# Second expert layer of a gated cross-attention stack: from every expert for every token to tiles of one expert's tokens

## The chip, the cores and the metric

The kernel runs on one core of one Trainium2 chip. The metric is the device time of one execution in microseconds (us); three runs of the kernel before took 1169.19, 1170.04 and 1170.63, median 1170.04. The core has five engines with queues of their own: PE (TensorE, products; its weight loads are shown apart as PEld), DVE (VectorE), ACT (ScalarE), POOL (GpSimd) and SP (SyncE, which here only starts DMAs). They wait for each other on semaphores.

## The reference, cut to what matters

There are 2048 tokens (32 sequences of 64) of 256 values in f32. Two layers follow each other, each with a gated cross-attention and a gated layer of experts:

```python
x = x + tanh(g_xattn[0]) * attention0(layernorm(x), ctx)
x = x + tanh(g_ffn[0])   * experts0(layernorm(x))        # 64 experts, 8 per token, and a shared one
x = x + tanh(g_xattn[1]) * attention1(layernorm(x), ctx, itok)
x = x + tanh(g_ffn[1])   * experts1(layernorm(x))        # 8 experts, 2 per token, and a shared one
```

The last line is what is changed most. With `xf` of 2048x256, `w1[e]` of 256x176 and `w2[e]` of 176x256:

```python
shared = silu(xf @ w_shared1) @ w_shared2
probs = softmax(xf @ w_router)                 # 2048 x 8
top_p, top_i = top_k(probs, 2); top_p /= sum(top_p)
comb = zeros((T, 8)); comb[t, top_i[t]] = top_p[t]
routed = sum(comb[:, e:e+1] * (silu(xf @ w1[e]) @ w2[e]) for e in range(8))
out = shared + routed
```

So the reference computes every expert for every token and weighs all but two with zero.

## The kernel before, in words

The tokens lie in `NT` = 16 tiles of `P` = 128. The program is a row of stages with a barrier of all engines between them: the input norm, first attention, routing, the first expert layer (`experts`), the second attention (`layer1_attention`) and the second expert layer (`layer1_experts`). In each stage every engine has its own program, written out by hand, and the order of its instructions is the order of that text. An f32 product appears in the trace as two instructions with a weight load each; a transpose is one product with the identity matrix.

**`experts` (first expert layer, not changed, read as a pattern).** For each of the 64 experts POOL gathers 128 rows with an indirect DMA (L1268). PE turns them (L1281), multiplies them by the gate and up weights, 176 columns wide (L1293), turns the inner rows (L1301) and multiplies them by the down weights (L1310). Work on neighbouring experts is interleaved.

**`layer1_attention`.** One step per tile of 128 tokens, and several tiles are in work at once. For tile t, PE's step does `front(t+1)` (L1749 and L1757: queries, then the products with the keys at L1766 and L1772), `turn_probs(t)` (L1790), `turn_scores(t+1)` (L1779), `weigh(t)` (L1800), `turn_x(t+2)` (L1734), and `project_out(t)` (L1808) with `latent(t+2)` (L1740) between its halves. ACT copies the turned scores and probabilities out of PSUM (`back` holds the copies of both the probabilities and the weighed values `u`) and takes exponents. DVE's step adds up the eight expert rows of a token (`combine`, L1997 to L2013), four before the `scores` (L2040, L2042) and four after, then sums (L2051). POOL subtracts the maxima (`less`, L1936), gathers the eight expert rows of tile t+4 (L1928) around it, and divides (`divided`, L1945). SP loads what each tile needs (L1695 to L1707) after a `preload` (L144) of the constants of the last stage, six DMAs, `w1` and `w2` of 1664 KB each among them.

**`layer1_experts`.** The nine experts (eight and the shared one) of 176 inner values are laid side by side as 1584 rows, padded to `MT` = 13 blocks of 128. `Normalise` (L805 to L818) takes statistics of all 16 tiles on DVE, one square root on ACT, and then normalises. PE turns the tiles (L844), and when all are turned makes the logits (L2147). For each of `NB` = 4 groups of 512 tokens, `up` (L2157) makes 13 blocks of 128x512, ACT takes the silu (L2212), `spread_shares` (L2165) makes the weight of each inner row and token by a small product, DVE multiplies (L2278), and `down` (L2174) sums the 13 blocks for each tile of 128 tokens. DVE adds the result to the residual `x3_all` (L2286) and ACT starts the store (L2216). The weights of the two best experts come from a chain of DVE operations on the logits (L2242 to L2271), beside the first group's up products. PE works on the up blocks of the next group before it does the down products of this one.

## Time and profile before

| | |
|---|---|
| median of 3 runs | 1170.04 us |
| profiled execution | 1176.09 us, span 1174.2 us |
| PE busy | 969.0 us (83%), 6552 instructions |
| DVE busy | 699.0 us (60%) |
| ACT busy | 472.1 us (40%) |
| POOL busy | 446.2 us (38%) |
| mean granted clock of PE | 0.915 of 2.4 GHz |

A busy share is a mean over stages with different limits; a stage is to be read by itself. Engine names with a q (SPq, ACTq) are the sequencers that start DMAs. "PEclk" is the clock granted to PE as a share of 2.4 GHz. A number in square brackets with an arrow is the idle time of the engine ahead of an instruction and what ended it.

### The profile page before, as it was taken

How to read it: one execution, taken by the hardware profiler on the slowest of the kernel's cores; microseconds unless marked ns; L12 is line 12 of the kernel's file. 1: busy time of each engine (PE TensorE's matmuls, PEld its weight loads, DVE VectorE, ACT ScalarE, POOL GpSimd, SP SyncE). 2: the span in 40 equal slices, each digit the busy share in tenths (PEclk: the TensorE clock that was granted, in tenths of full speed). 3: DMA queues.
4: the chain of work that ended last, by engine and by line, in shares of the span. 5: the costliest groups of instructions: out<-in, count | busy, mean ns of one | idle time of the engine just before them, and what ended most of it. 6: DMA issues, size and time to landing. Idle time of an engine off the chain costs nothing. (4 is left out here: it accounts for less than half of the span.)

```text
span 1174.2 us, 21193 instructions
## 1 busy us (share of the span) xinstructions
PE 969.0 (83%) x6552; PEld 609.6 (52%) x6552; DVE 699.0 (60%) x1581; ACT 472.1 (40%) x928; POOL 446.2 (38%) x591
## 2 busy tenths in 40 slices
PE   1588888888886787499925789999999598999998
PEld 1244444444434443389823567677667363465577
DVE  5478878778865676657744677777775524212210
ACT  1056666666674312156611345455545232211100
POOL 0644544545400102188836677777752100000000
PEclk9979999999997957689956989999999788999999
DMA  4601010010000222789945334444430000000001
GB/s 137 233 15 35 21 37 25 31 32 23 20 21 14 69 72 79 201 264 339 331 123 180 126 81 88 86 89 88 83 62 6 0 1 0 1 18 0 18 1 36
DMA packets 80406, 90.53 MB, mean 77 GB/s; under 512 B 20284, under 2 KB 73301, under 8 KB 79861
## 3 DMA queue, kind: packets, MB, share of 16 engines
q1 hardware_dynamic: 57493, 51.95, 14.3%
q0 software_dynamic: 9216, 25.18, 9.5%
q10 hardware_dynamic: 13632, 12.59, 3.2%
q8 instruction: 35, 0.57, 0.2%
q14 instruction: 30, 0.25, 0.1%
HBM read 67.85 MB, written 19.47 MB: 74 GB/s over the span
## 5 line engine op out<-in xcount | busy, mean ns | idle before, releaser
L714 DVE TENSOR_REDUCE a_top<-a_mx 128x2 f32<-128x512 f32 x256 | 170.2, 683 | 46.2 <-PE a_mx L480 44.6
L634 ACT ACTIVATE a_prob<-a_sc 128x512 f32<-128x512 f32 x256 | 151.4, 602 | 100.7 <-PE a_sc L489 100.1
L1928 POOL DMA_INDIRECT b_rows<-d_y,b_ix x128 | 134.4, 1050 | 57.8 <-issue 37.1
L489 PE MATMUL a_sc<-a_qkT 50*128 50x256 bf16 x512 | 95.6, 279 | 15.3 <-DVE a_top L714 12.9
L480 PE MATMUL a_mx<-a_qkT 48*128 48x256 bf16 x512 | 98.5, 286 | 11.3 <-DVE a_qkT L706 8.3
L2157 PE MATMUL f_ph<-f_xT,constants 128*128 128x512 f32 x208 | 104.7, 636 | 0.8 <-ACT f_hT L2212 0.8
L2174 PE MATMUL f_po<-constants,f_hT 128*128 128x256 f32 x416 | 90.9, 379 | 0.0
L2212 ACT ACTIVATE f_hT<-f_ph 128x512 f32<-128x512 f32 x52 | 30.9, 597 | 146.2 <-PE f_ph L2157 146.2
L2174 PEld LDWEIGHTS f_po<-constants,f_hT 128*128 128x128 f32 x416 | 78.5, 189 | 11.9 <-issue 0.7
L542 PE MATMUL a_pv<-a_prob,a_va 128*32 128x256 f32 x1024 | 79.2, 393 | 2.5 <-ACT a_prob L634 0.8
L1757 PE MATMUL b_pb<-b_qc,constants 96*128 96x128 f32 x512 | 68.7, 291 | 9.1 <-DVE b_qr L2029 5.4
L1808 PE MATMUL b_pd<-bp,b_u 128*128 128x256 f32 x256 | 63.5, 394 | 13.3 <-ACT b_u L1890 13.3
L2278 DVE TENSOR_TENSOR f_hT<-f_hT,f_pw 128x512 f32<-128x512 f32 x52 | 35.3, 688 | 64.7 <-ACT f_hT L2212 63.8
L1268 POOL DMA_INDIRECT e_x<-d_xn,e_ids x64 | 66.5, 1040 | 10.8 <-POOL e_ids L1260 10.5
L1757 PEld LDWEIGHTS b_pb<-b_qc,constants 96*128 96x128 f32 x512 | 63.1, 201 | 12.6 <-DVE b_qr L2029 8.1
L489 PEld LDWEIGHTS a_sc<-a_qkT 50*128 50x128 bf16 x512 | 30.1, 95 | 69.9 <-DVE a_top L714 24.6
L356 POOL TENSOR_TENSOR a_ra<-a_qkv,c_cos 128x256 f32<-128x256 f32 x16 | 11.6, 726 | 133.3 <-DVE a_qkv L701 133.3
L2157 PEld LDWEIGHTS f_ph<-f_xT,constants 128*128 128x128 f32 x208 | 38.0, 198 | 42.9 <-issue 41.2
L1808 PEld LDWEIGHTS b_pd<-bp,b_u 128*128 128x128 f32 x256 | 47.5, 195 | 23.9 <-ACT b_u L1890 18.4
L2286 DVE SCALAR_TENSOR_TENSOR f_y<-f_po,f_tg,x_all 128x256 f32<-128x256 f32 x16 | 7.7, 484 | 81.4 <-PE f_po L2174 81.4
L1936 POOL TENSOR_TENSOR b_s<-b_s,b_top 128x512 f32<-128x512 f32 x32 | 34.4, 1078 | 51.7 <-DVE b_top L2042 51.6
L2029 DVE TENSOR_TENSOR b_qr<-b_pb,constants 128x512 f32<-128x512 f32 x64 | 43.9, 690 | 16.3 <-PE b_pb L1757 14.8
(271 smaller groups left out, 1967.9 us busy)
## 6 DMA issues: line engine op xcount, KB each, us to landing
e_gu<-in_gu SPq DMA_DIRECT2D x48, 176.0 KB
d_y<-e_y ACTq DMA_DIRECT2D x64, 128.0 KB
e_dn<-in_dn SPq DMA_DIRECT2D x48, 88.0 KB
constants<-in_w SPq DMA_DIRECT2D x2, 1664.0 KB
ahead_gu<-in_gu SPq DMA_DIRECT2D x16, 176.0 KB
ln_x<-in_x SPq DMA_DIRECT2D x4, 512.0 KB, 5.1
a_xn<-x_all SPq DMA_DIRECT2D x16, 128.0 KB
a_cx<-in_ctx SPq DMA_DIRECT2D x16, 128.0 KB, 2.2
```

The lines of the kernel that those rows point to most:

```text
L480: mm = pe.matmul(mx[h % 2][:, c, :], t[rows, 0, h // 2, c, :], t[rows, 1, h // 2, :, :], start=True, stop=True)
L489: mm = pe.matmul(sc[h % 2][:, c, :], t[rows, 1, h // 2, c, :], t[rows, 0, h // 2, :, :], start=True, stop=True)
L542: mm = pe.matmul(pv[g % 2][32 * j:32 * j + 32, 0, :], va[tl.par][:, c, h, :], prob[h % NPROB][:, c, :], start=(c == 0), stop=(c == 1), ski ...
L634: act.activation(prob[h % NPROB][:], sc[h % 2][:], ACT.Exp, scale=float(HD0) ** -0.5).then_inc(exp_done, 1)
L714: dve.tensor_reduce(top[tl.par][:, h // 2, h % 2, :], mx[h % 2][:], AX.X, ALU.max).then_inc(max_done, 1)
L1268: pool.indirect_dma_start(x[e.par][:], None, xn2, bass.IndirectOffsetOnAxis(ap=ids[e.par][:, 0:1], axis=0), bounds_check=T - 1, oob_is_err ...
L1757: mm = pe.matmul(pb[f % 2][:, j, :], wqr[:, 4 * f + j, :], qc[:], start=True, stop=True)
L1808: mm = pe.matmul(out, u[:, hp].rearrange("p b q -> p (b q)"), bp[:, hp, :], start=(hp == 0), stop=(hp == HP - 1))
L1928: pool.indirect_dma_start(rows[tl.par][:, k, :], None, y_in, bass.IndirectOffsetOnAxis(ap=ix[tl.par][:, k:k + 1], axis=0), bounds_check=NO ...
L2029: dve.tensor_tensor(qr[:, 4 * f:4 * f + 4, :].rearrange("p h (b q) -> p (h b) q", q=S), pb[f % 2][:].rearrange("p h (b q) -> p (h b) q", q=S),
L2157: mm = pe.matmul(ph[(b.par * MT + m) % 2][:], w1[:, c, m * P:(m + 1) * P], xT[:, c, tokens], start=(c == 0), stop=(c == KC - 1))
L2174: mm = pe.matmul(po[j % 2][:], hT[b.par][:, m, j * P:(j + 1) * P], w2[:, m, :], start=(m == 0), stop=(m == MT - 1))
```

## The change

In the second expert layer each token's two best experts are found, each of the 4096 pairs of token and expert gets a slot, and the slots of one expert fill whole tiles of 128. `ROWS1` = 39 tiles are always run. The tile's expert number is read on PE into a register (`value_load`), and the weights of the products are taken at an address worked out from it. The steps of the new stage are:

1. Statistics and normalising go in four quarters; each pair of turned tiles is followed by the logits of the pair before it (`logits_of`). SP stores the normalised rows to DRAM.
2. DVE marks the best and second-best expert of each token; PE counts, for each token and expert, the earlier tokens of that expert (`positions`); DVE works out each pair's slot and two one-hots of it; POOL multiplies one of them by the token number; PE multiplies the two one-hots (`spread`), which gives the token of each slot. Beside it PE makes the shared expert's up products (`shared_up`), and then its down products (`shared_down`), which DVE adds to the residual.
3. For each of the 39 tiles POOL gathers 128 token rows, PE turns them (`turn_rows`), multiplies them by `w1` of the tile's expert, 176 columns (`up`), ACT takes the silu, PE turns the result (`turn_inner`) and multiplies it by `w2` (`down`), DVE copies it out and SP stores it by slot.
4. When all is stored, POOL fetches for each of the 16 token tiles the rows of the first and of the second expert, 32 indirect DMAs (`fetch`), and DVE adds them, weighed, to the residual; ACT stores in quarters.

`w2` is now laid out by expert in 18 parts (`down_weights`) and comes in 32 DMAs; with eight other constants 40 DMAs stand in the second attention's preload. In the second attention the products with the keys are taken out of `front` as `products` and follow `turn_probs`, `weigh` comes before `turn_scores`, ACT follows that order, and DVE does all of `combine` before the scores.

```diff
@@ layer1_attention, PE @@
                     mm.then_inc(qr_mm, 1)
+
+            def products(tl):
                 held.wait_ge(k_in[tl.par], tl.half * 32 + 32)
...
                 turn_probs(tl)
                 if ahead:
+                    products(tl.plus(1))
+                weigh(tl)
+                if ahead:
                     turn_scores(tl.plus(1))
-                weigh(tl)
@@ ACT @@
+                turned_probs(tl)
                 if ahead:
                     raw_scores(tl.plus(1))
-                back(tl)
+                weighed(tl)
@@ DVE @@
                 if tl.before(3):
-                    combine(tl.plus(3), range(0, 4))
+                    combine(tl.plus(3), range(K0))
                 if tl.before(1):
                     scores(tl.plus(1))
-                if tl.before(3):
-                    combine(tl.plus(3), range(4, K0))
-                if tl.before(1):
                     sums(tl.plus(1))
@@ layer1_experts @@
+ROWS1 = -(-(TOP1 * T + E1 * (P - 1)) // P)
+if (TOP1 * T + E1 * (P - 1)) % P:
+    ROWS1 -= 1
+NGX, NGY = 16, 8
...
+        def _(pool):
...
+            def gather(j):
+                if j >= NGX:
+                    pool.wait_ge(r_turned, j - NGX + 1)
+                pool.indirect_dma_start(x[j % NGX][:], None, xn_rows,
+                                        bass.IndirectOffsetOnAxis(ap=from_u[:, j:j + 1], axis=0),
+                                        bounds_check=T - 1, oob_is_err=False).then_inc(x_in[j % NGX], 16)
...
+            for j in range(N1):
+                gather(j)
+            for j in range(N1 - NGY, N1):
+                pool.wait_ge(y_sent[j % NGY], sent(j)[1])
+            for t in range(NT):
+                for k in range(2):
+                    fetch(k, t)
...
+        def _(pe):
...
+            for s in range(2):
+                shared_up(s)
+            positions()
+            for s in range(2, 8):
+                shared_up(s)
+            spread()
             for t in range(NT):
+                shared_down(t)
...
+            def up(j, e):
+                pe.wait_ge(rT_done, j + 1)
...
+                for c in range(KC):
+                    mm = pe.matmul(ph[j % 2][:, 0:I1], rT[j % 2][:, c, :], w1[:, c, bass.ds(e * I1, I1)],
                                    start=(c == 0), stop=(c == KC - 1))
...
+            pe.wait_ge(whose_done, 1)
+            expert_of = {}
+            for s in range(-2, N1 + 1):
+                if s + 2 < N1:
+                    expert_of[s + 2] = pe.value_load(whose_u[0:1, s + 2:s + 3], min_val=0, max_val=E1 - 1)
+                    turn_rows(s + 2)
+                if 0 <= s + 1 < N1:
+                    up(s + 1, expert_of[s + 1])
+                if 0 <= s < N1:
+                    turn_inner(s)
+                if s >= 1:
+                    down(s - 1, expert_of[s - 1])
...
@@ DVE, the chain between the counts and the tokens of the slots @@
+            link(dve.tensor_tensor(high[:], spot[:], low[:], ALU.subtract))
+            wide = [P, 2 * NT, N1]
+            dve.tensor_tensor(onehigh[:], tens[:].unsqueeze(1).to_broadcast(wide),
+                              high[:].unsqueeze(2).to_broadcast(wide), ALU.is_equal).then_inc(onehigh_done, 1)
+            for k in range(2):
+                tl = slice(k * NT, (k + 1) * NT)
+                dve.tensor_tensor(onelow[:, tl], iota[:].unsqueeze(1).to_broadcast([P, NT, P]),
+                                  low[:, tl].unsqueeze(2).to_broadcast([P, NT, P]), ALU.is_equal
+                                  ).then_inc(onelow_done, 1)
```

## Rows read from the trace of the kernel before

**Rows 1.** Chain that ended last, its shares of the span by line.

```profile
by line: PE f_ph L2157 8.4%; PE f_po L2174 7.7%; PE f_pw L2165 1.3%; PE f_po L2147 0.9%; PE f_turn L844 0.5%; DVE f_stats L810 0.4%; DVE f_hT L2278 0.4%; issue 0.1%; ACT f_xT L850 0.1%; DVE f_shareT L2271 0.1%; ACT L805 0.1%; ACT L2221 0.1%
```

**Rows 2.** Busy us by stretch: length, PE, PEld, DVE, ACT, POOL, PEclk, DMA share, GB/s.

```profile
502.00:589.00 87.00, 86.66 (x552) 78.03 (x553) 62.71 (x166) 53.63 (x184) 72.83 (x116) 0.97 0.96 313
926.00:1174.20 248.20, 228.57 (x788) 137.02 (x788) 65.91 (x139) 41.39 (x67) 0.00 (x0) 0.94 0.03 9
```

**Rows 3.** Groups of the last stage: shapes, count, busy us, mean ns, idle before.

```profile
L2157 PE MATMUL f_ph<-f_xT,constants 128*128 128x512 f32 x208 | 104.7, 636 | 0.8 <-ACT f_hT L2212 0.8
L2174 PE MATMUL f_po<-constants,f_hT 128*128 128x256 f32 x416 | 90.9, 379 | 0.0
```

**Rows 4.** Start of the last stage in order of time: start us, us, engine.

```profile
926.96 5.32 DVE L810 BATCH_NORM_STATS2 f_stats<-x_all 128x6 f32<-128x256 f32 x16
...
943.46 10.15 PE L2147 MATMUL f_po<-constants,f_xT 128*128 128x8 f32 x64 [0.68 <-ACT f_xT L850]
...
953.72 0.29 DVE L2242 COPY f_logit<-f_po 128x128 f32<-128x128 f32 x1 [13.10 <-PE f_po L2147]
```

**Rows 5.** A one-hot in the routing stage, a group of the whole span.

```profile
L1142 DVE TENSOR_TENSOR r_onec<-constants,r_cpos 128x1024 f16<-128x1024 f32 x16 | 19.5, 1217 | 0.0
```

**Rows 6.** One tile of the first expert layer, PE in order of time.

```profile
510.54 0.38 PE L1281 MATMUL e_pt<-c_ident,e_x 128*128 128x128 f32 x2
510.75 0.76 PE L1293 MATMUL e_pg<-e_gu,e_xT 128*128 128x176 f32 x4
511.35 0.60 PE L1310 MATMUL e_py<-e_dn,e_hT 88*128 88x256 f32 x2
511.79 0.27 PE L1301 MATMUL e_ph<-c_ident,e_h 128*88 128x128 f32 x1
511.90 0.27 PE L1281 MATMUL e_pt<-c_ident,e_x 128*128 128x128 f32 x1
```

**Rows 7.** From issue to landing of the small load at L1695.

```profile
DMA to landing us min/median/max: 1.5/2.1/3.8
```

**Rows 8.** Sixteenth gather of the second attention and its first reader.

```profile
627.51 1.00 POOL L1928 DMA_INDIRECT b_rows<-d_y,b_ix  x1 [0.30 <-issue]
...
630.35 0.48 DVE L1997 SCALAR_TENSOR_TENSOR b_moe<-b_rows,wk,b_x_old 128x256 f32<-128x256 f32 x1 [5.34 <-DMA b_rows<-d_y,b_ix]
```

**Rows 9.** The last store's issue, in order of time.

```profile
1170.27 0.38 ACTq L2216 DMA_DIRECT2D out<-f_y  x1
```

**Rows 10.** A period of the second attention: PE, then DVE, then POOL.

```profile
764.64 1.95 PE L1749 MATMUL b_pb<-b_qc,aw 96*128 96x128 f32 x16
...
770.51 1.09 PE L1766 MATMUL b_pc<-b_qn,b_krT 64*64 64x512 f32 x8
...
773.39 1.09 PE L1790 MATMUL b_pd<-c_ident,b_p 128*128 128x128 f32 x8
...
777.55 1.99 PE L1808 MATMUL b_pd<-bp,b_u 128*128 128x256 f32 x8 [0.78 <-ACT b_u L1890]
...
781.54 1.95 PE L1749 MATMUL b_pb<-b_qc,aw 96*128 96x128 f32 x16
...
775.16 0.69 DVE L2040 TENSOR_TENSOR b_s<-b_pb,b_mask 128x512 f32<-128x512 f32 x1 [1.47 <-PE b_pb L1779]
...
777.80 2.45 DVE L1997 SCALAR_TENSOR_TENSOR b_moe<-b_rows,wk,b_moe 128x256 f32<-128x256 f32 x4
...
781.78 0.18 DVE L2013 BATCH_NORM_AGGREGATE b_mv<-b_stats 128x2 f32<-128x6 f32 x1
...
783.59 1.04 POOL L1945 TENSOR_TENSOR b_p<-b_e,b_total 128x512 f32<-128x512 f32 x1 [0.59 <-DVE b_total L2054]
```

**Rows 11.** End of SP's preload, the next load, and POOL's gather after it.

```profile
639.51 0.90 SPq L144 DMA_DIRECT2D constants<-in_w  x2
652.93 0.33 SPq L1695 DMA_DIRECT2D b_ix<-d_idx  x1
...
656.66 1.04 POOL L1928 DMA_INDIRECT b_rows<-d_y,b_ix  x1
```

More of the change, by code:

```diff
@@ L2133, in layer1_experts @@
-        down_mm, y_done = gs("f_down_mm"), gs("f_y")
-        stored = [gs(f"f_stored{i}") for i in range(2)]
+        rev = sb("rev", [P, E1])
+        hits = sb("hits", [P, E1 * 2])
+        tens = sb("tens", [P, N1])
+        tok_1 = sb("tok_1", [P, NT])
+        best = sb("best", [P, 2, NT])
+        same, word = sb("same", [P, NT, E1]), sb("word", [P, NT, E1])
+        mark = sb("mark", [P, NT])
+        less = sb("less", [P, NT, E1])
+        pick = sb("pick", [P, 2, NT, E1])
+        selb = sb("selb", [P, NT + 1, E1], BF16)
@@ L2178, in step @@
-            def step(b, ahead=True):
-                if ahead:
-                    for m in range(MT):
-                        up(b.plus(1), m)
-                        spread_shares(b.plus(1), m)
-                down(b)
-            for m in range(MT):
-                up(Tile(0, 0), m)
-            pe.wait_ge(parts_done, 1)
-            for n in range(2):
-                for j in range(8):
-                    mm = pe.transpose(pw[n][0:32, :].bitcast(BF16)[:, j * P:(j + 1) * P], parts[:, 8 * n + j, :],
-                                      identb[:])
-                mm.then_inc(share_mm, 1)
@@ new lines, in positions @@
+            def positions():
+                pe.wait_ge(sel_done, 2)
+                pe.matmul(pos[:], earlier[:], selb[:], start=True, stop=False, skip_group_check=True)
+                for t in range(NT):
+                    after = NT - t
+                    mm = pe.matmul(pos[:, t + 1:NT + 1, :], onesb[:],
+                                   selb[:, t, :].unsqueeze(1).to_broadcast([P, after, E1]), start=False,
+                                   stop=(t == NT - 1), skip_group_check=True)
+                mm.then_inc(pos_done, 1)
@@ new lines, in down @@
+            def down(j, e):
+                pe.wait_ge(hT_done, j + 1)
+                if j >= 2:
+                    pe.wait_ge(y_done, j - 1)
+                else:
+                    pe.wait_ge(sh_out, NT)
+                for m in range(2):
+                    mm = pe.matmul(po[j % 2][:, 0:D], hT[j % 2][:, m, :],
+                                   w2[:, bass.ds(e * 2 + m, 1), :].rearrange("p o d -> p (o d)"), start=(m == 0),
+                                   stop=(m == 1))
+                mm.then_inc(down_done, 1)
@@ L2230, in _ @@
+            act.wait_ge(gap_done, 1)
+            act.activation(gap[:], gap[:], ACT.Exp).then_inc(exp_done, 1)
+            for q in range(NG):
+                act.wait_ge(summed, GT * (q + 1))
+                act.dma_start(out[q * GT * P:(q + 1) * GT * P, :].rearrange("(t p) d -> p t d", p=P),
+                              x3_all[:, GT * q:GT * (q + 1), :]).then_inc(stored, 16)
+            act.wait_ge(stored, 16 * NG)
         @block.vector
@@ new lines, in _ @@
+            statistics(1)
+            normalise(0)
+            statistics(2)
+            normalise(1)
+            statistics(3)
+            normalise(2)
+            normalise(3)
+            dve.memset(selb[:, NT, :], 0.0).then_inc(sel_done, 1)
+            for i in range(2):
+                dve.memset(h[i][:, I1:2 * P], 0.0)
+            dve.tensor_scalar(rev[:], iota[:, 0:E1], -1.0, float(E1), ALU.mult, ALU.add)
+            dve.tensor_scalar(hits[:], iota[:, 0:2 * E1], float(P), None, ALU.mult)
@@ new lines, in _ @@
+            dve.tensor_tensor(selb[:, 0:NT, :], pick[:, 0], pick[:, 1], ALU.add).then_inc(sel_done, 1)
+            dve.wait_ge(pos_done, 1)
+            most = [P, E1, 2 * E1]
+            link(dve.tensor_tensor(over[:], pos[:, NT, :].unsqueeze(2).to_broadcast(most),
+                                   hits[:].unsqueeze(1).to_broadcast(most), ALU.is_gt))
+            link(dve.tensor_reduce(tiles[:], over[:], AX.X, ALU.add))
+            link(dve.tensor_tensor(lower[:], tiles[:].unsqueeze(1).to_broadcast([P, E1, E1]), below[:], ALU.mult))
```

419 lines of the change are left out of this document (288 added, 131 removed).

## The prediction

> **What bounds the kernel now.** I read the page from the top, then the busy time by stretches, then the groups of the last stage, then that stage's first 27 us in order of time. The profiled execution took 1176.1 us (span 1174.2), 6.1 above the median of the runs shown, 1170.04; the sum is made on the first and the difference goes to the second. The chain that ended last runs through TensorE (PE) in the last stage [rows 1], and the stretches say why: from 926 to the end PE is busy 228.6 of 248.2 us at a granted clock of 0.94, nothing else above 66 us [rows 2]. Two groups are most of it: every expert's up product for every token, 208 instructions, 104.7 us, and every expert's down product, 416, 90.9 us [rows 3]. An f32 product with a full tile shows as two instructions, each loading its weights; one of 256 columns costs 0.2185 us (90.9 / 416), one of 512 costs 0.50. The stage lasts from 926.96 to 1174.2, 247.2 us. So here a product not made is time, as long as what replaces it keeps PE busy.
>
> **The last stage, step by step.** Each token uses 2 of 8 experts. The change groups tokens by expert in 39 tiles of 128 slots and pays for that with a longer front, a loop on registers, and a fetch at the end.
>
> Front: statistics, normalising, transposes and logits took 26.6 us (926.96 to 953.6), with the transposes waiting for the whole norm and the logits for all transposes [rows 4]. In quarters, VectorE (DVE) has the same 13 us of work, PE follows behind it, and the last transposes and logits stick out: I take 20 us; bounds 16 (PE only pays the last pair) and 24.
> Selection: 12 linked DVE operations on 128x128 at 0.29 [rows 4] plus a link of about 0.04, 4 us; 17 small products, 1.5 to 2. At 26 us.
> Placing: ten linked small operations, 2.8 us; the one-hot of 32x39 is 1248 elements and the two of 16x128 are 2048 each, at 1.217 us per 1024 [rows 5]: 1.5 + 4.8. POOL's two products of 624 elements run beside these. The 32 products of a one-hot are no dearer than the logits' 0.16 each (10.15 / 64 [rows 4]), so the last 16, which alone come after, take at most 2.5 us; they have half as many weight loads as f32 products, and I take 1. At 36 us. The shared up product, 32 instructions of 0.50, 16 us, stands in PE's queue beside this chain and is hidden; the chain is the longer one. If it had no such cover, it would cost its 16 us.
> Shared down: 64 instructions of 0.2185, 14.0 us, PE's own; with a stall at its third tile, to 51 us. The first gathers leave at 37 us and land under it.
>
> Loop: a tile of the first expert layer is nearly the same work: two transposes, four instructions of 176 columns, two of 256, one transpose, in 1.36 us from one start to the next (510.54 to 511.90), PE never idle [rows 6]. From the starts: 0.21 for two transposes, 0.60 for four up instructions, 0.44 for two down ones, 0.11 for a transpose. The new tile has four transposes (0.43), four up (0.60), four down (0.87): 1.88 us, rounded. ACT has two copies or silus (some 0.75 us), DVE two copies (0.84), SP a store, POOL a gather at 1.30 us (below), sixteen ahead; all are below 1.88. Unlike before, PE's sequencer must read the tile's expert number from SBUF, and form addresses from it; register loads are not in the trace. Bounds of the load: nothing, when it runs while queued products keep PE busy, P = 1.88 us; and a DMA's whole way from issue to landing, median 2.1 us [rows 7], fully exposed, P = 3.98. All that a tile waits for is made one step earlier, so the sequencer may run ahead; I take P = 2.1 us, near the lower end, the products hiding most of it. Filling and emptying add 3.5. The loop: 39 x 2.1 + 3.5 = 85.4.
> The Trainium skill, "Runtime: NRT & Kernel Launch", section "Instruction fetch mechanics", gives some 200 ns a register for such loads from HBM, and in "The launch sequence" 1.3 us for a few; no row here shows one. By the first, P is 1.88 to 2.1; by the second, an estimate, about 2.7, and the loop 109 us.
>
> End: the 32 fetches wait for the last stored tile, so nothing covers them. Last product to first fetch: a DVE copy, an issue, a landing, 2.8 us. An indirect DMA costs POOL 1.00 and 0.30 before the next; the first add began 1.84 us after the last one's end (628.51 to 630.35) [rows 8]. 32 x 1.30 = 41.6; 1.84; an add and its wait 0.6; and from the last store's issue to the end 3.9 us (1170.27 to 1174.2) [rows 9]. Sum 50.7 us, PE idle. If the indirect DMAs were 1.0 apart it would be 41.
>
> The stage: 51 + 85.4 + 50.7 = 187.1 us in place of 247.2, a gain of 60.1.
>
> **Second attention.** A period of PE is 16.9 us (764.64 to 781.54), with one idle piece, 0.78, before L1808, which waits for the copies of u [rows 10]. In the new order the turned scores stand between the weighing and this wait, and cover it: 16.1 us. But DVE now does all eight parts of `combine` before the scores. Its idle 1.47 us before the scores is too short for the moved half (777.80 to 781.96, 4.2 us), so the scores start 2.8 us later than in this trace, and the chain scores, maxima, POOL's subtraction, three gathers, division ends that much later, while PE asks for the probabilities 2.9 us earlier, ahead of the products. The division ended at 785.63 (two of 1.02 from 783.59), and the old order asked at 773.39 + 16.9 = 790.3, 4.7 us of slack. Without the 0.59 in which POOL waited for the totals, the division ends 788.0 (17.5 after the start of L1766 at 770.51), and PE may use its second half 0.47 after its first: the period p solves p = 16.1 + (17.1 - p), 16.6 us. Gain 0.25 to 0.3 over some 14 periods: 3.5 us. Bounds: 11 gained (16.1 holds) and 4 lost (half a microsecond more in that chain, p = 17.2).
> On SP, the preload ahead of its loop goes from 6 DMAs to 40 (8 constants and 32 pieces of w2). At 0.47 apart the 34 more last 16 us, from 640.4 to 656.4; the load of the fifth tile's indices was issued at 652.93 and POOL used it at 656.66, in a ramp where POOL goes from gather to gather [rows 11]. It lands about 658.5: 2 us lost (0 to 4). The loads for w2 are long done when used.
>
> **Sum.** -60.1 - 3.5 + 2 = -61.6: 1114.5 us on the profiled execution, and 6.1 less on the median: 1108 us.
>
> **Rivals.**
> A. The sequencer is the bound. Layer 0's tile shows 22 matrix instructions and their waits in at most 1.36 us, so 24 in at most 1.48; with a blocking load at the shortest landing, 1.5 us [rows 7], P = 3.0. Then 105.2 (51 + 3.5 + 50.7) + 117 = 222.2, and the kernel is at 1144. For it: a load is in program order and no row shows one hidden. Against: 1.36 was PE's bound, not the sequencer's, and a load within the core should be shorter than a DMA.
> B. Slower. The load does not overlap at all: PE drains its queue before each, 1.88 + 2.1 = 3.98 a tile. The stage takes 105.2 + 155.2 = 260.4 us, and the kernel is at 1182. It decides from P = 3.68, where 39 P eats the gain and the 1.5 of attention. For it: all other work in the loop hangs on PE. Against: nothing that the load needs comes from this loop, and every dependency is a step old. A granted clock at its lower level (1.2 GHz) would give the same: 1.88 doubles to 3.76. The layer 0 tiles ran at 0.97 over 87 us with the same mixture [rows 2].
> C. Attention turns slower, p = 17.2, by the DVE order alone, with the loop as forecast: 1116. Inside the range.
> That the change doesn't do what it says is out: the tile count is fixed at 39, 4992 slots against 2048 x 8 expert rows, whatever the routing.
>
> **How the numbers follow.** Forecast 0.62 (P below 2.4, C within it as 0.1), A 0.27 (P 2.4 to 3.5), B 0.06, and 0.05 for the front or end being off by more than 15 us in either direction. The time is the forecast's, 1108. Its lower end: P = 1.88 (-8.6), attention at 16.1 (-7.5), front 4 shorter: 1088; I take 1086. The upper end holds most of A: 1150. Faster by over 0.2% (2.3 us, about what a measurement of this kernel can tell from no change): 0.93, that is all but B and a sliver of A; same 0.02; slower 0.05.
>
> **What would show it.** In the trace after: the start-to-start of the tile's first transpose, near 2.1 us (1.9: the load is hidden; 3: A; 4: B), with PE's idle pieces at the load; logits done about 20 us into the stage, the loop beginning about 51; 32 fetches at 1.30 us with PE silent, 50 us to the end; in attention a period of 16.6 us with no wait before L1808 and a short one before L1790; POOL's first gather in its loop 2 us late. I am wrong if the loop's period is over 2.4, or if PE's clock falls in it, or if the stage is not near 187 us.

## The result, and the profile after

The changed kernel takes 1102.22 us (median of 4 runs, 1098.27 to 1105.24) against 1170.34 of the kernel before on the same chip: ratio 0.9409, interval 0.937 to 0.9448. A second set, on another chip, gave 0.9414 (0.9392 to 0.9435). The forecast was 1108, range 1086 to 1150.

The page of the changed kernel: busy us, share of the span, instructions; then the granted clock of PE in 40 slices of the span.

```profile
PE 863.2 (78%) x6472; PEld 580.3 (53%) x6473; DVE 705.5 (64%) x1666; ACT 472.5 (43%) x964; POOL 525.2 (48%) x664
PEclk9979999999999695667998578999999996899965
```

PE lost 106 us of work and POOL gained 79. But the span fell by only 74 us, as PE now stands idle for the last 52 us, nearly all of the last two slices. The last stage by stretches (length, PE, PEld, DVE, ACT, POOL, PEclk, DMA share, GB/s), to be read against the second line of [rows 2]:

```profile
915.30:939.60 24.30, 19.88 (x96) 19.66 (x97) 12.89 (x60) 8.33 (x15) 0.00 (x0) 0.52 0.25 87
939.60:958.00 18.40, 17.86 (x84) 8.79 (x85) 13.48 (x27) 4.78 (x8) 6.45 (x2) 0.90 0.00 1
958.00:973.00 15.00, 14.26 (x66) 10.81 (x64) 8.71 (x23) 0.00 (x0) 10.69 (x11) 1.00 0.31 82
973.00:1048.60 75.60, 75.30 (x468) 67.53 (x466) 33.14 (x79) 28.40 (x80) 28.27 (x29) 1.00 0.40 117
1048.60:1100.50 51.90, 0.03 (x1) 0.00 (x0) 15.30 (x37) 0.00 (x0) 32.26 (x32) 0.54 0.42 127
```

The 247.2 us of before are now 185.2: logits, choosing and placing, shared down products, the loop over 39 tiles, the fetch at the end. The first stretch has a mean granted clock of 0.52, the fourth has PE busy to 0.3 us, and in the fifth PE is idle while POOL issues fetches and DVE adds what they bring. The two groups of [rows 3], 196 us, are gone; their place is taken by the groups of the loop, of which the down product is this one (busy us, mean ns, idle before):

```profile
L2370 PE MATMUL f_po<-constants,f_hT 128*128 x156 | 40.2, 380 | 0.0
```

The loop in order of time (start us, us, engine):

```profile
995.19 0.38 PE L2339 MATMUL f_turn<-c_ident,f_x 128*128 128x128 f32 x2
995.40 0.76 PE L2349 MATMUL f_ph<-constants,f_rT 128*128 x4
996.00 0.38 PE L2360 MATMUL f_pt<-c_ident,f_h 128*128 128x128 f32 x2
996.22 1.03 PE L2370 MATMUL f_po<-constants,f_hT 128*128 x4
997.09 0.38 PE L2339 MATMUL f_turn<-c_ident,f_x 128*128 128x128 f32 x2
```

This tile takes 1.90 us from start to start, and no line has idle time in brackets; from the first to the last of the 39 results the mean is 1.855 us a tile. In the same loop stand the register loads of the expert number, the operation that no row of before showed. PEldq is PE's sequencer; the columns are count, then ns at least, median and at most, then the first and last start:

```profile
L2379 PEldq TENSOR_LOAD <-f_whose_u x39: 296/302/497, 971.8 to 1041.0; - x39
L2379 PEldq FUSED_REGOPS  x39: 151/151/165, 972.4 to 1041.3; - x39
L2379 PEldq SEQ_ASSERT  x39: 18/18/32, 972.6 to 1041.5; - x39
```

Some 0.47 us of the sequencer a tile, while PE works on what was queued before. The front and the end of the stage in order of time:

```profile
939.92 0.29 DVE L2490 TENSOR_REDUCE f_best<-f_lg 128x16 f32<-128x128 f32 x1 [10.24 <-PE f_lg L2271]
...
950.67 6.45 POOL L2240 TENSOR_TENSOR f_val<-f_onehigh,f_tok 128x624 f16<-128x624 f16 x2 [44.30 <-DVE f_onehigh L2516]
...
957.17 0.57 PE L2321 MATMUL f_lg<-f_val,f_onelow 128*128 128x39 f16 x16 [0.54 <-POOL f_val L2240]
...
972.76 0.38 PE L2339 MATMUL f_turn<-c_ident,f_x 128*128 128x128 f32 x2
...
1051.64 1.00 POOL L2251 DMA_INDIRECT f_xn_all<-d_y,f_spot_u  x1 [37.16 <-DMA d_y<-f_y]
1052.94 1.00 POOL L2251 DMA_INDIRECT f_xT<-d_y,f_spot_u  x1 [0.30 <-issue]
...
1092.36 0.99 POOL L2251 DMA_INDIRECT f_xT<-d_y,f_spot_u  x1 [0.30 <-issue]
...
1094.33 1.67 DVE L2571 SCALAR_TENSOR_TENSOR x_all<-f_xT,f_share,x_all 128x256 f32<-128x256 f32 x4
```

Logits at +24.6 us from the start of the stage (915.32), DVE's one-hot at +35.2, PE's `spread` ends at +42.4, the loop begins at +57.4, 32 fetches follow at 1.30 us.

The second attention, PE in order of time, against [rows 10]:

```profile
772.90 1.95 PE L1749 MATMUL b_pb<-b_qc,aw 96*128 96x128 f32 x16
775.34 4.09 PE L1757 MATMUL b_pb<-b_qc,constants 96*128 96x128 f32 x32 [0.48 <-ACT b_qn L1867]
...
785.36 1.99 PE L1810 MATMUL b_pd<-bp,b_u 128*128 128x256 f32 x8
...
789.36 1.95 PE L1749 MATMUL b_pb<-b_qc,aw 96*128 96x128 f32 x16
```

This period is 16.5 us (789.36 - 772.90) where [rows 10] had 16.9. Rounds differ by some tenths: the nine from 706.73 to 856.30 last 16.62 on average, and the eight from 714.01 to 849.05 in the trace of before 16.88. The wait before the output product is gone, and another stands before the rotated queries: 3.9 us in the 100 from 750 to 850, where the old one took 4.7.

### The profile page after: what moved, and what is told of

Read it like the earlier page. It is cut to its first block and busy times, and to the rows that moved or that the text cites. A ratio compares the mean times of both kernels' runs of the same rounds, so it can differ in the third digit from the quotient of the medians.

```text
span 1100.5 us, 21917 instructions
## 1 busy us (share of the span) xinstructions
PE 863.2 (78%) x6472; PEld 580.3 (53%) x6473; DVE 705.5 (64%) x1666; ACT 472.5 (43%) x964; POOL 525.2 (48%) x664
## 5 line engine op out<-in xcount | busy, mean ns | idle before, releaser
L1936 POOL DMA_INDIRECT b_rows<-d_y,b_ix x128 | 137.5, 1074 | 53.1 <-issue 31.4
L1757 PE MATMUL b_pb<-b_qc,constants 96*128 96x128 f32 x512 | 71.4, 299 | 13.3 <-ACT b_qn L1867 8.3
L1757 PEld LDWEIGHTS b_pb<-b_qc,constants 96*128 96x128 f32 x512 | 66.1, 209 | 18.2 <-ACT b_qn L1867 10.7
L1810 PE MATMUL b_pd<-bp,b_u 128*128 128x256 f32 x256 | 61.9, 386 | 1.3 <-ACT b_u L1897 1.2
L1944 POOL TENSOR_TENSOR b_s<-b_s,b_top 128x512 f32<-128x512 f32 x32 | 33.5, 1046 | 56.9 <-DVE b_top L2050 56.8
L627 ACT COPY a_qkT<-a_ma 128x1024 bf16<-128x1024 bf16 x32 | 32.3, 1010 | 38.2 <-PE a_ma L437 38.2
L437 PE MATMUL a_ma<-c_identb,a_parts 128*128 128x128 bf16 x512 | 42.7, 232 | 6.5 <-POOL a_parts L383 6.5
L2246 POOL DMA_INDIRECT f_x<-d_xn,f_from_u x39 | 39.0, 999 | 18.4 <-issue 8.5
L437 PEld LDWEIGHTS a_ma<-c_identb,a_parts 128*128 128x128 bf16 x512 | 32.5, 103 | 21.5 <-issue 14.1
L480 PEld LDWEIGHTS a_mx<-a_qkT 48*128 48x128 bf16 x512 | 30.2, 95 | 22.6 <-issue 9.2
L2370 PE MATMUL f_po<-constants,f_hT 128*128 x156 | 40.2, 380 | 0.0
L2059 DVE TENSOR_REDUCE b_total<-b_e 128x8 f32<-128x512 f32 x32 | 21.3, 667 | 28.6 <-ACT b_e L1882 28.6
```

Source lines behind the costliest of these rows:

```text
L437: mm = pe.transpose(out[:, 2 * j + c, :], parts[tl.par][:, a, g:g + 2, :].rearrange("p h s -> p (h s)"), identb[:])
L480: mm = pe.matmul(mx[h % 2][:, c, :], t[rows, 0, h // 2, c, :], t[rows, 1, h // 2, :, :], start=True, stop=True)
L1757: mm = pe.matmul(pb[f % 2][:, j, :], wqr[:, 4 * f + j, :], qc[:], start=True, stop=True)
L1810: mm = pe.matmul(out, u[:, hp].rearrange("p b q -> p (b q)"), bp[:, hp, :], start=(hp == 0), stop=(hp == HP - 1))
L1936: pool.indirect_dma_start(rows[tl.par][:, k, :], None, y_in, bass.IndirectOffsetOnAxis(ap=ix[tl.par][:, k:k + 1], axis=0), bounds_check=NO ...
L2370: mm = pe.matmul(po[j % 2][:, 0:D], hT[j % 2][:, m, :], w2[:, bass.ds(e * 2 + m, 1), :].rearrange("p o d -> p (o d)"), start=(m == 0), sto ...
```

## The experiments

Several kernels here have the last stage of the changed kernel, some with one thing altered; `after` is the changed kernel, `after_again` the same once more on the chip of some of the others, and the rest are told of below. Their traces are best compared by its parts: the start of the stage (the memset of `eps` on DVE), the first turned tile (start of the loop), the last copy of a tile's result, the end.

| kernel | stage begins | to the loop | loop | end | stage |
|---|---|---|---|---|---|
| after | 915.3 | 57.5 | 75.9 | 51.8 | 185.2 |
| after_again | 920.6 | 57.5 | 76.0 | 52.1 | 185.6 |
| experts_only | 920.5 | 57.3 | 76.0 | 52.0 | 185.3 |
| fixed_expert | 916.2 | 58.6 | 75.0 | 51.8 | 185.4 |
| loads3 | 916.0 | 58.7 | 119.3 | 51.9 | 229.9 |
| loads6 | 913.7 | 60.3 | 195.9 | 51.7 | 307.9 |
| one_fetch | 920.8 | 57.6 | 75.9 | 30.7 | 164.2 |
| warm | 917.6 | 56.6 | 75.9 | 51.8 | 184.3 |
| wide_early | 918.8 | 56.9 | 75.9 | 51.8 | 184.6 |
| wide_fine | 916.7 | 57.2 | 75.9 | 51.8 | 184.9 |

The stage repeats to a few tenths, while its start moves by 7 us between kernels that are alike up to there (all but experts_only). So differences of 2 to 4 us between medians are at the limit of what these runs tell, and the parts of the stage say more.

**Which half of the change is worth what.** The attention functions of one kernel put into the other.

```diff
-def layer1_attention(...):      # the one of before
+def layer1_attention(...):      # the one of after; all else as before
```

> Before with the attention edits alone (order on PE and ACT, whole combine ahead of the scores on DVE); the last stage is the old one, and the four extra constant loads are not in. Theory: the attention stage is worth what it is shorter in the trace of after, 324.9 - 318.8 = 6.1 us, at 16 rounds of 0.3 to 0.4 us each: median 6 us under before, ratio 0.995. Rival 1 (the prediction's term, 3.5 us): ratio 0.997. Rival 2: the stage is shorter in that one profile by chance or by the stage ahead of it, and the edit does nothing: ratio 1.000. In the trace: period of a head pair 16.5 us (theory) against 16.9 (rival 2).

Measured: 1168.86 us, ratio 0.9966 (0.9945 to 0.9988), that is 4.0 us (1.4 to 6.4) under before. The prediction's 3.5 lies in that interval, close to its middle, and the 6.1 us that I read from two traces at its upper end. The stage by itself, from its first load to the start of the last stage, lasts 324.9 us in the trace of before, but 322.2 and 321.7 in two other kernels with its old order on PE (the DVE order alone, and experts_only), and 316.5 to 319.7 in the nine kernels below with both edits and the new last stage (322.2 in att_only, whose profiled execution was its slowest). So the 6.1 had the longest of the old ones in it.

```diff
-def layer1_attention(...):      # the one of after
+def layer1_attention(...):      # the one of before; all else as after
```

> After with the old attention order; the last stage and its loads are the new ones. Theory: the last stage alone is worth 247.2 - 185.2 = 62.0 us: 1108 us, ratio 0.947, and this and the attention edits add up to after's 68 us. The four extra loads and the longer SP chain in the attention stage cost nothing: the stage lasts 325 us as in before. Rival: the preload costs the 2 us that the prediction charged, and the stage lasts 327 us and the run 1110 us. A second rival: the attention edits give the last stage a different start (clock), and the two don't add up.

Measured: 1109.56 us, ratio 0.9479 (0.945 to 0.9508), 61.1 us under before; the stage lasts 185.3 us against 247.2, 61.9 less. The two parts make 65.1, both together 68.7 (66.2 to 71.2) and 69.2 in the two sets: they add up within the intervals. This kernel has all 34 further preload DMAs (40 for 6, not the four more that the expectations speak of) with the old order, and its attention stage takes no longer than before (321.7 us for 324.9; its L1749, the first line of each round, spans 271.8 us from first to last start, for 273.3), so the preload costs nothing that can be seen.

**What the register load costs.** It is repeated, its value unchanged.

```diff
-                    expert_of[s + 2] = pe.value_load(whose_u[0:1, s + 2:s + 3], ...)
+                    for again in range(3):      # 6 in loads6
+                        expert_of[s + 2] = pe.value_load(whose_u[0:1, s + 2:s + 3], ...)
```

> After with the register load of each tile's expert done three times in place of once; nothing else changes. One load takes 0.30 us (the load) + 0.15 (the register operations behind it) + 0.02 (the assertion) of PE's queue, from after's trace. Theory A: the queue runs ahead of the engine, which is busy 75.3 of 75.6 us, and has 1.9 us per tile: three loads (1.4 us) are still mostly hidden; loop 76 to 84 us, kernel 0 to 8 us over after. Rival: the load stands in line with the matmuls (each further one is paid in full): 2 x 0.47 x 39 = 37 us over after, 1139 us.

Measured: 1148.28 us, ratio 0.9806 (0.9773 to 0.984), 44.5 us over after (0.9414 x 1172.5 = 1103.8 on this chip).

> After with the register load of each tile's expert done six times in place of once. Theory A: the queue becomes the bound: six loads are 2.8 us of queue, with the rest of what the queue does for a tile some 3 to 3.6 us in place of 1.905: 39 x 1.1 to 1.7 = 43 to 66 us over after (1145 to 1168 us). Rival (each further load is paid in full from the first on): 5 x 0.47 x 39 = 92 us over after, 1194 us. Together with three loads: theory A has the two on a bent line, the rival on a straight one through after.

Measured: 1225.37 us, ratio 1.0464 (1.0433 to 1.0495), 121.6 us over after, slower than before.

Both are above what theory A allowed, and at first sight the rival's straight line: 45 us for two more, 122 for five. The trace of the kernel with three loads, PE in order of time:

```profile
1018.37 0.41 PE L2339 MATMUL f_turn<-c_ident,f_x 128*128 128x128 f32 x2 [0.82 <-issue]
1018.62 0.86 PE L2349 MATMUL f_ph<-constants,f_rT 128*128 x4
1019.31 0.38 PE L2360 MATMUL f_pt<-c_ident,f_h 128*128 128x128 f32 x2
1019.53 1.03 PE L2370 MATMUL f_po<-constants,f_hT 128*128 x4
1021.47 0.41 PE L2339 MATMUL f_turn<-c_ident,f_x 128*128 128x128 f32 x2 [0.90 <-issue]
```

PE stands idle by "issue", that is with nothing to wait for that the profile shows, ahead of the first instruction behind the loads, 31.5 us in all; the loop is 43.4 us longer. The time per tile (first to last copy of a result, 38 steps) is 1.855 us with one load, 2.853 with three, 4.708 with six. From three to six that is 0.62 a load, more than the 0.47 of its three rows; the rest of a tile is then 2.853 - 3 x 0.62 = 1.0 us of sequencer, and with one load 1.62. That is below PE's own 1.855. So the line can still be bent between one load and three, with only 0.24 us a tile to spare (PE's clock was 0.79 in the loop with six and 0.97 with three, which may make the 0.62 somewhat too high). What decides is no load at all. The next kernel leaves out the tile's own expert number, so most of its results are not the reference's.

```diff
-                    expert_of[s + 2] = pe.value_load(whose_u[0:1, s + 2:s + 3], ...)
+                    expert_of[s + 2] = (s + 2) // 5
```

> After without the register load: tile j takes the weights of expert j // 5, known when the program is built, so most tiles go through another expert's weights than their own; the number and form of all other instructions is the same. Bent line (a load takes 0.62 to 0.67 us of PE's queue, the rest of a tile 1.0 us, and PE's own work is 1.9 us; worked out from the trips of 2.9 us at three loads and 4.7 us at six): the single load is hidden, and the kernel runs as after, within 1 us. Straight line (45 us for two loads more, so 22 us for one): 22 us under after, loop 54 us in place of 76.

Measured: 1102.75 us, ratio 0.9405 (0.9389 to 0.9422), against 0.9414 (0.9392 to 0.9435) of the changed kernel beside it:

> The changed kernel once more, on the chip of the three kernels beside it, so that these are compared with it and not across chips. Ratio to before 0.94, as the first time (0.937 to 0.945).

So the first load is hidden and each further one is paid almost whole. The line is bent, as theory A has it, but at 1.4 loads; theory A's sizes fell, since the step per load was taken too low and the rest of the sequencer's work, 1.0 us a tile, was left out for three loads and put at 0.2 to 0.8 for six. With three loads the kernel is much what rival A of the prediction described: 2.85 us a tile and 1148 us measured, 3.0 and 1144 there.

**What the end costs.**

```diff
             for t in range(NT):
-                for k in range(2):
+                for k in range(1):
                     fetch(k, t)
...                                             # DVE's additions of them are left out in the same way
```

> After with the results of each token's second expert left out: neither their 16 fetches at the end nor the 16 additions. Theory: the tail is a row of 32 indirect fetches at 1.30 us each on POOL's queue with nothing beside it, so 16 fewer give back 16 x 1.30 = 20.8 us: 52 -> 31 us, kernel 1082 us. Rival: the tail is bound by what the transfers move or by the additions behind them, which overlap the fetches; then it gives back less, 10 us or under.

Measured: 1081.29 us, ratio 0.9222 (0.9201 to 0.9242): 22.5 us less than the changed kernel beside it (0.0192 x 1171.75). The end took 30.7 us in place of 51.8, 21.1 less, 16 x 1.30 = 20.8. So each fetch is paid in full, at the pitch of POOL's queue, and the additions left out with them save nothing that can be seen; the other 9.9 us of the 30.7, the wait for the stored tiles and what follows the last fetch, stay as they were (10.2 of 51.8).

**What holds the clock down at the front.** PE does nothing from 913.7 to 919.7, and the clock goes from 1.00 to 0.50 in that gap.

```diff
+            for i in range(60):
+                pe.matmul(ph[0][:, 0:P], onesb[:], onesb[:], start=True, stop=True)
             for f in range(NT // 2):
                 pe.wait_ge(xn_done, 2 * f + 2)
```

> After with 60 bf16 matmuls of 128x128 (no one reads their result) at the start of the last stage, where PE waits for the first normalised rows. In after's trace PE does nothing from 913.7 to 919.7 us, the granted clock falls from 1.00 to 0.50, and PE then takes 20 us for the transposes and logits at 0.50, until 943 us; in the prediction this term was 20 us and came to 24.6. Theory: the gap is what costs the clock. Filled, the clock stays up, the 20 us of transposes and logits shrink until VectorE's rows are the bound (normalised by 929.2 us, last logits some 2 us later): logits done at 931 to 933 in place of 939.7, and the kernel 6 to 9 us faster than after, 1095 us. Rival 1: the clock falls anyway (the fillers run at 0.50, take 6.4 us and delay the first transpose): 0 to 2 us slower. Rival 2: the clock stays, but the gain is given back behind it, as the counting on VectorE and the shared expert's matmuls set the start of the loop: under 2 us.

Measured: 1103.69 us, ratio 0.9407 (0.9383 to 0.9431), no different from after. PE in order of time, with the fillers (the 60 products that no one reads) in:

```profile
917.53 3.51 PE L2276 MATMUL f_ph<-constants 128*128 128x128 bf16 x60 [1.57 <-PEq L98]
921.97 1.31 PE L2283 MATMUL f_turn<-c_ident,f_xn_all 128*128 128x128 f32 x8 [0.92 <-DVE f_xn_all L2469]
923.30 1.16 PE L2271 MATMUL f_lg<-constants,f_xT 128*128 128x8 f32 x8
925.04 1.11 PE L2283 MATMUL f_turn<-c_ident,f_xn_all 128*128 128x128 f32 x4 [0.59 <-DVE f_xn_all L2469]
925.95 1.71 PE L2271 MATMUL f_lg<-constants,f_xT 128*128 128x8 f32 x8
```

Its stretches:

```profile
920.00:925.00 5.00, 3.51 (x35) 2.77 (x32) 4.79 (x23) 2.61 (x6) 0.00 (x0) 0.91 0.29 102
925.00:930.00 5.00, 4.96 (x25) 4.96 (x25) 4.17 (x17) 1.37 (x3) 0.00 (x0) 0.50 0.37 132
930.00:935.00 5.00, 5.00 (x26) 5.00 (x27) 1.51 (x11) 1.17 (x2) 0.00 (x0) 0.50 0.55 189
```

The clock stays up over the gap: the first eight logits take 1.16 us. Then it falls near 924.1, the next eight take 1.71, and it stays at 0.50 through stretches with no pause in them, until the 512-column products of the shared expert come. None of the three expectations had that. The stage begins its loop 0.9 us earlier, no more.

A pause of PE of 0.92 us lies before that fall and one of 0.59 just behind it (the next expectation has PE busy throughout, which is so only from 925.04 on), so this run alone does not clear idle time of it. The trace of the kernel before does. There 24 transposes begin at 936.14 with the clock at 0.50, and it rises at about 940.7, while nothing but transposes is made. The 64 logits follow in one row without a pause, from 943.46 to 953.61, and the clock falls among them:

```profile
943.46:947.00 3.54, 3.54 (x32) 3.54 (x32) 0.00 (x0) 1.25 (x1) 0.00 (x0) 1.00 0.00 0
947.00:948.00 1.00, 1.00 (x9) 1.00 (x8) 0.00 (x0) 0.00 (x0) 0.00 (x0) 0.76 0.00 0
948.00:953.60 5.60, 5.60 (x28) 5.60 (x27) 0.00 (x0) 0.00 (x0) 0.00 (x0) 0.50 0.00 0
```

So a fall needs no idle time here, and it came in the row of 8-column products, where the row of transposes had brought a rise. The next kernel puts 512-column products early; it is the same work in another order.

```diff
                 if f:
                     logits_of(f - 1)
+                if f in (2, 3):
+                    shared_up(f - 2)
...
-            for s in range(2):
+            for s in range(2, 4):
                 shared_up(s)
             positions()
-            for s in range(2, 8):
+            for s in range(4, 8):
```

> After with the shared expert's first two groups of matmuls (each two of 512 columns) among the transposes and logits of the last stage, behind the logits of pairs 1 and 2, in place of behind all logits; the same instructions in another order. With fillers ahead of the front the clock still fell to 0.50 at 924.5 us, with TensorE busy throughout on transposes and on logits of 8 columns, and it rose in both kernels (after 943 us) as soon as the 512-column matmuls came. Theory: it is the kind of matmul that holds the clock down, so wide ones among them raise it for pairs 3 to 7: the logits end no later than in after (24.6 us from the start of the stage) though 2 to 3.5 us of work come ahead of them, and the kernel is 1 to 4 us faster than after, 1101 us. Rival: the clock stays at 0.50 until the unbroken row of wide matmuls; logits end 3.5 us later, and the kernel is 2 to 3.5 us slower.

PE in order of time:

```profile
927.56 1.72 PE L2271 MATMUL f_lg<-constants,f_xT 128*128 128x8 f32 x8
929.13 3.43 PE L2281 MATMUL f_ph<-f_xT,constants 128*128 128x512 f32 x4
932.39 0.60 PE L2291 MATMUL f_turn<-c_ident,f_xn_all 128*128 128x128 f32 x4
932.83 0.96 PE L2271 MATMUL f_lg<-constants,f_xT 128*128 128x8 f32 x8
...
959.72 0.71 PE L2323 MATMUL f_lg<-f_val,f_onelow 128*128 128x39 f16 x16 [2.66 <-POOL f_val L2240]
960.27 14.99 PE L2304 MATMUL f_po<-constants,f_hs 128*128 128x256 f32 x61
```

As to the clock the theory held: behind the first wide products it is at its upper level, eight logits take 0.96 us in place of 1.72, and the logits end at +22.9 us from the start of the stage (941.62 - 918.75) in place of +24.6, with 5.4 us of other work done before them. As to the time it fell: 1106.42 us, ratio 0.9448 (0.9423 to 0.9474), not faster than after, and the stage is 0.6 us shorter, no more. Of the 1.7 us, 0.9 reach the start of POOL's products (+34.5 for +35.4), as the counts wait behind other wide products, which begin with the clock down again (0.50 from 943 to 945), and 0.5 reach the loop. The products moved ahead save nothing themselves: they were hidden beside the placing before, and PE now waits there, 2.66 us in the last line but one, for POOL's product, the slowest part of that chain.

**The end in finer pieces**, on top of that order: additions tile by tile, and the last four tiles stored as 2 + 1 + 1.

```diff
             for q in range(NG):
-                for k in range(2):
-                    for i in range(GT):
+                for i in range(GT):
+                    for k in range(2):
...
-            for q in range(NG):
-                act.wait_ge(summed, GT * (q + 1))
+            cuts = [0, 4, 8, 12, 14, 15, 16]
+            for a, b in zip(cuts, cuts[1:]):
+                act.wait_ge(summed, b)
```

> The same with a finer end: the additions of a token tile's two results follow each other (tile by tile in place of expert by expert in a group of four), and the last four tiles are stored as 2 + 1 + 1 in place of 4. In after's trace the last fetch is issued at 1092.36 us, four additions (1.67 us) come behind it from 1094.33, the store of 512 KB is issued at 1096.03 and the kernel ends at 1100.5. Theory: one addition and a store of 128 KB behind the last fetch, 1.2 us off the additions and 1 to 2 us off the store: 2 to 3 us faster than the kernel beside it. Rival: what follows the last fetch is latency, not size: the store takes as long (4.5 us from issue to the end), and only 1.2 us goes.

Measured: 1102.93 us, ratio 0.9408 (0.9388 to 0.9429). The median is 3.5 us under the kernel beside it, but the end of the stage is 51.8 us in both, as in after: the last addition began at 1096.57 us, 3.1 behind the issue of the last fetch (1093.49), and 4.5 us lie between its end and the end of the span. In after three of the four additions are made while the last fetch is still on its way (a fetch and its landing take 2.85 us in the chain that ended last). So the trace gives none of the expected gain, and the medians' difference is not explained by it; the start of the stage (916.7 and 918.8) moved by 2.1. No version here beats the changed kernel by more than can be told.

**Which attention edit counts.** The new order of PE and ACT, with DVE as before; then the reverse.

```diff
                 turn_probs(tl)
                 if ahead:
+                    products(tl.plus(1))
+                weigh(tl)
+                if ahead:
                     turn_scores(tl.plus(1))
-                weigh(tl)
...                                             # and ACT's copies in that order, as in the change
```

> Before with the new order of TensorE and ScalarE in the second attention alone (output matmuls in two halves around the next tile's latent, copies of the fold moved); VectorE's combine stays split in two around the scores. Both attention edits together measured 4.0 us (1.4 to 6.4). The prediction put the whole 3.5 us on the stall of TensorE ahead of the output matmuls (0.2 us of each 16.9 us round). Theory: this order is the one that counts: ratio 0.997, first to last L1749 of the stage 266 us as in the kernels with both edits (264 to 268) against 272 to 273 in those with neither. Rival: it needs the combine moved too (the exponents come late otherwise): ratio 1.000, 272 us.

(What the edit moves is what the diff shows; the output products in two halves around `latent`, of which this expectation speaks, are in the kernel before too.)

```diff
-                    combine(tl.plus(3), range(0, 4))
+                    combine(tl.plus(3), range(K0))
                 if tl.before(1):
                     scores(tl.plus(1))
-                if tl.before(3):
-                    combine(tl.plus(3), range(4, K0))
-                if tl.before(1):
                     sums(tl.plus(1))
```

> Before with VectorE's combine in one piece ahead of the scores alone. Theory: by itself it delays the scores by the half combine that now comes ahead of them and gains nothing: ratio 0.999 to 1.003, first to last L1749 272 us or more. Rival: it alone gives the 4 us (ratio 0.997, 266 us).

Measured: the PE and ACT order alone 1181.65 us, ratio 1.0082 (1.0063 to 1.0102), 9.6 us *slower* than before; the DVE order alone 1171.61, ratio 0.9992 (0.997 to 1.0013), nothing. Together they gave -4.0, on another chip. The first and last start of L1749 in the stage, one line for each kernel in the order before, PE and ACT order alone, DVE order alone:

```profile
L1749 PE MATMUL b_pb<-b_qc,aw x256: 272/275/582, 627.7 to 901.0; 96*128 96x128 f32 x128
```

```profile
L1749 PE MATMUL b_pb<-b_qc,aw x256: 272/275/581, 625.9 to 906.5; 96*128 96x128 f32 x128
```

```profile
L1749 PE MATMUL b_pb<-b_qc,aw x256: 272/275/582, 623.7 to 896.1; 96*128 96x128 f32 x128
```

273.3, 280.6 and 272.4 us; with the old attention and the new last stage 271.8; in the ten kernels with both edits 264.2 to 268.1. Where the order of PE alone loses its time, in its trace, PE and then DVE:

```profile
784.74 2.05 PE L1757 MATMUL b_pb<-b_qc,constants 96*128 96x128 f32 x16
788.11 2.05 PE L1757 MATMUL b_pb<-b_qc,constants 96*128 96x128 f32 x16 [1.32 <-DVE b_qr L2037]
...
781.25 2.45 DVE L2005 SCALAR_TENSOR_TENSOR b_moe<-b_rows,wk,b_moe 128x256 f32<-128x256 f32 x4
...
785.32 0.69 DVE L2059 TENSOR_REDUCE b_total<-b_e 128x8 f32<-128x512 f32 x1
...
787.37 1.28 DVE L2037 TENSOR_TENSOR b_qr<-b_pb,constants 128x512 f32<-128x512 f32 x2
```

PE's first rotated queries are made at 784.74, but DVE comes to them only at 787.37: ahead in its queue stand the second half of `combine` (2.45 us), what follows from it, and the sums. PE waits 1.32 us, 9.1 us in the 100 us from 750 to 850. In the kernel with both edits `combine` is done before the scores, in the time in which DVE has nothing to do anyway (3.51 and 2.67 us idle before the scores in two rounds of the kernel with PE's order alone), and this wait is not there.

## Why the prediction came out as it did

The time and most steps held; four terms were mis-sized and the roles in the attention stage were misread.

- **What bounds the kernel, and that a product not made is time**: held. The stage went from 247.2 to 185.2 us; predicted 187.1.
- **Front, 51 us**: measured 57.4. The logits came at +24.6, not +20 (bound 24). The step that failed is the durations: they were those of [rows 4], where the granted clock was 0.69 on average (926.96 to 953.6) and the logits' 0.16 us a mean of both levels, and this stretch ran at 0.52, a logit product at 0.21. Filling the idle gap did not mend it. In the kernel before the clock rose among transposes and fell in the unbroken row of logits; with the two in turn, pair by pair, it stayed down until 512-column products came.
- **Placing, 10 us**: from the counts (945.86) to the end of `spread` (957.7) 11.9 us. "POOL's two products of 624 elements run beside these" was right in kind and wrong in size: they took 6.45 us, ended last of the chain, and PE waited 0.54 us for them (2.66 in the kernel with the early wide products). [Rows 10] have POOL's f32 product of 512 elements at 1.04 us; by that, 1.3 each. They took 3.2 each, beside DVE's one-hots with two SBUF inputs (which ended at 956.02). The Trainium skill, "GPSIMD Engine Reference", section "Specifications", says that the two engines share their SBUF interface and contend when DVE has two SBUF inputs. The rows do not bear it out as the cause: the second product had DVE idle for its last 1.1 us and took 3.27 us, the first, with DVE at work throughout, 3.21, and it is the same to 0.01 us in all ten kernels with this stage. No run took DVE's work away whole or made the product in f32, so the cause stays open.
- **Shared expert hidden**: just so. PE was busy 17.86 of 18.4 us beside the choosing and placing: it was level with that chain, not behind it.
- **Loop, 39 x 2.1 + 3.5 = 85.4 us**: measured 75.9. P was 1.855, at the lower bound of 1.88, so the load cost nothing; the largest miss, 9.5 us. The term mis-sized is the 0.22 us a tile for a load not quite hidden. The margin that decided was in neither bound: the sequencer needs 1.0 us a tile without a load and 0.62 for each, 1.62 in sum against 1.855. Rivals A and B needed one load to cost what three or five do. Rival A also misread its row: the tile of [rows 6] has 9 products, 18 instructions with the weight loads and not 22, so by its own reasoning the 1.48 us would be 1.81 and P 3.3. The Trainium skill, "Runtime: NRT & Kernel Launch", section "Instruction fetch mechanics", has some 200 ns a register for loads from HBM, and by it the prediction put P at 1.88 to 2.1. The load, here from SBUF, took 302 ns, and what it added to the queue, with the register work behind it, was 620; P came at the bottom of that range because none of it was exposed.
- **End, 50.7 us**: 51.7 to 52.1 in the nine kernels with all fetches. The pitch of 1.30 us from [rows 8] held for all 32, and the kernel with half of them gave it back.
- **Attention, -3.5 us**: timed -4.0 (1.4 to 6.4). The period was to be 16.6 and was 16.62 on average; the wait before L1808 went, as said. (The sum for the division's end gives 787.84 where 788.0 was written, and so a period nearer 16.5.) The short new wait was to stand before the probabilities and stands before L1757 (0.48 us in the round shown, 3.9 in six). There ACT copies the folded queries at 774.72, behind exponentials that it begins only at 773.66, having waited for POOL's subtraction: the late scores were the right cause, and what they would hold up was not. The step that failed is the charge to DVE's new order. The prediction had it as a delay with a price of its own (rival C, "by the DVE order alone"). Alone it costs nothing, and it is what makes the other order pay: without it that order loses 9.6 us.
- **Preload, +2 us**: 0. The reading of [rows 11] was wrong: POOL's gathers from 656.66 on used the fourth tile's indices, loaded at 634.16, and the fifth tile's turn came eight gathers later, at 667.13. So the later load had slack, and experts_only shows the stage no longer.
- **The difference of 6.1 between the profiled execution and the median**: rightly set aside. The profile of before entered the attention stage at 602.09, that of after at 596.57, with the same code up to there, and the profiled execution of after (1102.3) was at its median.

In sum, 1108 was 5.8 us too high. The last stage has 1.9 of it (front +6.4, loop -9.5, end +1.2). Attention and preload, forecast at -1.5, have 4.6 by the one pair of traces (-6.1) and 2.5 by the timing of the edits alone (-4.0); what is left between is within what these runs can tell. That the stage came out so near was in part luck: misses of 6 and 9 us stood against each other.

## What to carry to other kernels

Cost a register load that steers a loop on the sequencer's account: add what the sequencer needs for the rest of the trip and compare with the engine's time, since in this loop the load was free below it and each further one was paid whole past it. An edit on one engine that looks like a cost may be what makes an edit on another pay, so try each alone before you credit either. Where a chain is level with the work beside it, nothing is gained by shortening only one of the two.

## What the runs showed of the hardware

- One register load from SBUF on PE's queue shows as 0.30 us (load), 0.15 (register operations) and 0.02 (assertion), and each beyond the first lengthened a tile of this loop by 0.5 to 0.6 us.
- PE was busy 5.00 of 5 us at a granted clock of 0.50 for some 20 us, with transposes and 8-column products in turn; four 512-column instructions later it was at 1.00. In the kernel before it rose among transposes alone and fell, at about 947.5, in a row of 8-column products without a pause. The eight logit products of a pair of tiles took 1.72 us at the lower level and 0.96 at the upper.
- POOL's product of 624 f16 elements took 3.2 us each time, whether DVE worked beside it throughout or for two thirds of it; one of 512 f32 elements took 1.04 in [rows 10].
- Indirect DMAs follow each other at 1.30 us on POOL's queue (1.00 and 0.30) over 32 in a row.
